# Last feed-forward put into the instruction plan, scan layers ordered batch by batch

**Profiler page.** The page is one execution under the profiler, slowest core; times in us unless marked ns, Lnnn a source line. Parts: engine busy times, 40 slices in busy tenths (PEclk is TensorE's granted clock), DMA queues, the critical chain, the costliest instruction groups (busy, mean ns, idle before and its releaser), DMA issues.

```text
span 2508.4 us, 36460 instructions
## 1 busy us (share of the span) xinstructions
PE 2336.4 (93%) x13236; PEld 1286.0 (51%) x13240; DVE 1417.8 (57%) x3164; ACT 1195.8 (48%) x2271; POOL 501.3 (20%) x634
## 2 busy tenths in 40 slices
PE   7887789999899999999999999999968999999998
PEld 6654555545455554555555555555534444444443
DVE  7755897857666675777777777777831111111101
ACT  5663577545556465565656665576741110011000
POOL 4431222312213122131313132223220000000000
PEclk7788899999999999999999999999998999999999
DMA  5000323202202012131302132213140000010000
GB/s 172 1 1 1 111 89 120 96 26 71 73 28 93 27 59 79 57 97 34 122 25 96 35 113 78 83 56 101 40 144 17 0 17 0 0 50 0 17 0 17
DMA packets 90182, 140.88 MB, mean 56 GB/s; under 512 B 8464, under 2 KB 63760, under 8 KB 89232
## 3 DMA queue, kind: packets, MB, share of 16 engines
q1 hardware_dynamic: 90016, 138.71, 16.8%
HBM read 81.93 MB, written 52.56 MB: 54 GB/s over the span
## 4 chain that ended last, share of the span: by engine, by line
PE 58%; issue 26%; DVE 6%; DMA 4%; ACT 3%; POOL 1%; SPq 1%; POOLq 0%; ACTq 0%; DVEq 0%
PE ps L1410 10%; PE ps L1370 8%; PE ps L1355 7%; PE ps L1389 6%; PE ps L1243 5%; PE ps L1425 5%; PE ps L1324 3%; PE ps L1329 3%; DMA scr_q<-big 3%; PE ps L1434 2%; PE ps L1457 2%; PE ps L1335 2%; ACT big L1674 1%; PE ps L1277 1%; DVE peaks L2114 1%
## 5 line engine op out<-in xcount | busy, mean ns | idle before, releaser
L2114 DVE TENSOR_REDUCE peaks<-ps 128x4 f32<-128x512 f32 x960 | 629.2, 684 | 286.9 <-PE ps L1324 167.1
L1674 ACT ACTIVATE big<-ps 128x512 f32<-128x512 f32 x960 | 548.6, 601 | 389.9 <-PE ps L1355 277.4
L1857 POOL TENSOR_SCALAR_AFFINE_SELECT big<-big 128x512 f32<-128x512 f32 x384 | 250.1, 665 | 1060.5 <-ACT big L1674 1060.2
L1222 PE MATMUL ps<-xt,big 128*128 128x512 f32 x896 | 390.7, 599 | 3.4 <-ACT xt L1533 3.4
L1355 PE MATMUL ps<-big 99*128 99x512 bf16 (+3 forms) x1536 | 349.5, 307 | 28.0 <-ACT big L1674 24.8
L1410 PE MATMUL ps<-big,xt 128*128 128x512 f32 (+1 forms) x768 | 295.9, 497 | 0.7 <-ACT xt L1695 0.7
L1222 PEld LDWEIGHTS ps<-xt,big 128*128 128x128 f32 x896 | 172.0, 192 | 220.0 <-issue 220.0
L1370 PE MATMUL ps<-big,vs 128*32 128x512 f32 (+3 forms) x3072 | 246.8, 449 | 8.6 <-POOL big L1857 8.4
L1663 ACT ACTIVATE ps<-cbf 128x512 f32<-128x512 bf16 x384 | 230.2, 602 | 33.4 <-DVE peaks L2114 28.6
L2098 DVE TENSOR_TENSOR big<-ps,t 128x512 f32<-128x512 f32 x56 | 38.8, 692 | 363.4 <-ACT t L1558 363.4
L1558 ACT ACTIVATE t<-ps 128x512 f32<-128x512 f32 x56 | 33.4, 597 | 356.4 <-PE ps L1222 356.4
(11 more groups left out here) (219 smaller groups left out, 2804.6 us busy)
## 6 DMA issues: line engine op xcount, KB each, us to landing
big<-scr_q SPq DMA_DIRECT2D x96, 384.0 KB, 4.0
scr_q<-big SPq DMA_DIRECT2D x48, 384.0 KB, 3.0
scr_q<-big SPq DMA_DIRECT2D x48, 256.0 KB, 2.9
big<-scr_k SPq DMA_DIRECT2D x48, 192.0 KB, 3.3
big<-in_ffn_gu SPq DMA_DIRECT2D x14, 512.0 KB, 8.0
scr_q<-big SPq DMA_DIRECT2D x48, 128.0 KB, 3.3
big<-in_attn_w SPq DMA_DIRECT2D x3, 1536.0 KB, 6.5
scr_k<-big SPq DMA_DIRECT2D x12, 384.0 KB, 2.5
```

The lines of the kernel that those rows point to most:

```text
L1222: mm = pe.matmul(ps[:, 2 * (m % 2) + k, :], w(c, m), xt[:, c, :], start=(c == 0), stop=(c == DC - 1))
L1674: act.activation(probs[:, i * S:(i + 1) * S], bank_of("exp", g, i), ACT.Exp, scale=1.0 / 16 if attn_of(n) == 1 else 0.25).then_inc(made["p ...
L1857: pool.affine_select(block_, block_, [[0, GQ], [1, P]], ALU.is_ge, zero, base=0, channel_multiplier=-1).then_inc(made["cut"], 1)
L2114: dve.tensor_reduce(to, blocks, AX.X, ALU.max, negate=True).then_inc(made["negmax"], 1)
```

**Old kernel.**

- time, median of 3: 2504.58 us (2501.6 to 2505.21)
- the profiled execution: 2510.19 us, span 2508.4 us
- TensorE (PE) busy: 2336.4 us, 93%
- VectorE (DVE) busy: 1417.8 us, 57%
- ScalarE (ACT) busy: 1195.8 us, 48%
- GpSimd (POOL) busy: 501.3 us, 20%
- mean granted TensorE clock: 0.957 of full speed

**Reference program.**

```python
x = L0_attn_x                                  # (4, 512, 512)
x = ln(x + scan_model(x))      # width 64, 4 layers: norm, silu, complex decay scan over rows, norm, 64-256-64 silu MLP
x = ln(x + fp4_product(x))     # bf16 product with dequantised 4-bit weights
x = ln(x + attention1(x))      # 32 heads of 16, 8 key heads, rope, causal softmax
x = ln(x + gated_ffn1(x))      # silu(x1) * x2, inner width 512
x = ln(x + attention2(x))
x = ln(x + experts(x))         # base product + top 2 of 8 rank-16 experts
x = ln(x + attention3(x))
# the last feed-forward, inner width 1792:
nx = x * rsqrt(mean(x * x) + 1e-5) * ln_w
x = ln(x + (silu(nx @ gate_w.T) * (nx @ up_w.T)) @ down_w.T)
```

**Change tried.** The last feed-forward becomes items of the plan, unrolled, with its own names (`x3`, `gate3`, `up3`, `down3`). The scaled rows, their transposes and the first four of 14 gate and up tiles of its first batch are dealt among the last attention unit; the scaled rows and transposes of each next batch stand ahead of the down products of the one before. Two of the seven weight pieces are loaded inside the last attention. Silu is computed from tanh on ScalarE and two VectorE operations. Normalisation and store go tile by tile of 128 rows. The scan layers are planned one batch after the other, batch 0 first, with batch 0's rows prepared for attention ahead of batches 1 to 3; the simulation keeps one queue per operation and batch for them. Two of the layers' buffers move out of the region that the probabilities use, so that the first `exp` waits for the first batch alone. The shift of the softmax is transposed over 96 columns, of which 24 rows are used, as before. The product of probabilities and values stays in two pieces.

```diff
+    if n == NIT - 1:
+        third = third_ffn(2 * NB)
+        at = third.index((0.86, ("gate3", 2 * NB, 0, 0)))
+        spread(44, 52, third[:at])
+        dealt += [(place * UNITS / 11, ("load_gu", k)) for k, place in enumerate((46.5, 68.5))]
+        third = third[at:third.index((0.86, ("gate3", 2 * NB, EARLY3, 0)))]
+        spread(60, 87, third)
     return sorted(dealt, key=lambda d: d[0])
...
-def layer(l, batches):
+def layers(q):
     items = []
-    for q in batches:
-        items += [("hln", l, q, 0), ("th", l, q, 0)]
-    for q in batches:
-        items += [("mod", l, q), ("hm", l, q), ("hln", l, q, 1), ("th", l, q, 1)]
-    for q in batches:
+    for l in range(NL):
+        items += [("hln", l, q, 0), ("th", l, q, 0), ("mod", l, q), ("hm", l, q), ("hln", l, q, 1), ("th", l, q, 1)]
         items += [("f", l, q, 0), ("f", l, q, 1), ("hd", l, q)]
-    return items
...
+EARLY3 = 4
+def third_ffn(n):
+    items = [(0, ("rms3", n))] + [(0.45, ("x3", n, c)) for c in range(DC)]
+    for m in range(M3):
+        items += [(0.86, ("gate3", n, m, c)) for c in range(DC)] + [(0, ("silu3", n, m))]
+        items += [(0.86, ("up3", n, m, c)) for c in range(DC)] + [(0, ("glu3", n, m))]
+    return items
...
-        return [("exp_full", k), ("pv_full", (n - 1, int(k[1] > 3))) if n else ("ut", (NL, NB - 1, 0))]
+        return [("exp_full", k), ("pv_full", (n - 1, int(k[1] > 3))) if n else ("y_full", ("l", 0, TJ - 1))]
...
-        for l in range(NL):
-            for item in layer(l, range(NB)):
-                self.put(item)
+        for item in layers(0):
+            self.put(item)
...
         for q in range(1, NB):
-            self.put(("hln", NL, q, 0))
-            self.put(("th", NL, q, 0))
-            if q == 1:
-                for item in four_bit(1):
-                    self.put(item)
+            for item in layers(q) + (four_bit(q) if q == 1 else []):
+                self.put(item)
         maxes = []
         for p in range(NIT * NPAIR):
...
+        for n in range(2 * NB, NIT):
+            items = [item for _, item in third_ffn(n)]
+            if n == 2 * NB:
+                items = items[items.index(("gate3", n, EARLY3, 0)):]
+            else:
+                items = items[1 + DC:]
+            for item in items:
+                self.put(item)
+            if n + 1 < NIT:
+                self.put(("rms3", n + 1))
+                for c in range(DC):
+                    self.put(("x3", n + 1, c))
+            for j in range(TJ):
+                for m in range(M3):
+                    self.put(("down3", n, j, m))
+                self.put(("y", "f", n, j))
+                self.put(("fin", n, j))
...
+        if kind == "pv" and item[1] == 8 * (NIT - 1) - 1 and item[2:] != (0,):
+            plan.append(("load_dn2",))
+        if kind == "pv" and item[1] == 8 * NIT - 1 and item[2:] != (0,):
+            plan.extend(("load_gu", k) for k in range(2, M3 // 2))
...
-        shp = sb("shp", [P, 2, TJ, 3, 8], BF16)
+        shp = sb("shp", [P, 2, 168], BF16)
+        parts3 = [shp[:, k, 0:96].rearrange("p (q s h) -> p q s h", q=TJ, s=3) for k in range(2)]
...
-        g = t1[:, 0:0 + 512], t2[:, 0:512]
-        wgu = big1[:].rearrange("p (c k n) -> p c k n", c=DC, k=2)
+        halves, tanhs = (t1[:, 0:512], t2[:, 0:512]), (rest[:, 0, :], rest[:, 1, :])
+        wgu = big1[:].rearrange("p (g c k n) -> p g c k n", g=M3 // 2, c=DC, k=2)
...
-        hf = [big1[:, 8192 + 512 * q:8704 + 512 * q] for q in range(3)] + [flat_ct[:, 0:512]]
+        hf = [big1[:, 8192:8704], wf[:, 2048:2560], wf[:, 2560:3072], flat_ct[:, 0:512]]
...
-            def load_x(st, b):
-                sp.wait_ge(sem["x_done"], st.x_ready(b))
-                for n in ("m_act", "m_full"):
-                    sp.wait_ge(sem[n], st.at(n, b - 1, DC) if b else st.at(n, 0, 0))
-                sp.dma_start(xa[:], x[:, b * TJ:(b + 1) * TJ, :]).then_inc(sem["xa_in"], 16)
...
+            def load_gate_up(k):
+                sp.wait_ge(made["exp_full"], counted("exp_full", 8 * NIT - 5 + 2 * min(k, 2), UNITS - 1))
+                if k > 2:
+                    sp.wait_ge(made["pv_full"], counted("pv_full", 8 * NIT - 1, 1))
+                for way in range(2):
+                    sp.dma_start(wgu[:, k, :, way, :], ins["ffn3_gu"][way, :, :, 256 * k:256 * (k + 1)]).then_inc(w_gu[k], 16)
+            def load_down_end():
+                sp.wait_ge(made["pv_full"], counted("pv_full", 8 * (NIT - 1) - 1, 1))
+                sp.dma_start(wdn2, ins["ffn3_down"][12 * P:].rearrange("(m p) n -> p m n", p=P)).then_inc(dn2_in, 16)
+            def store(n, j):
+                sp.wait_ge(made["fxn"], counted("fxn", n, j))
+                sp.dma_start(out[n % NB, j * P:(j + 1) * P, :], x_rows(n, j)).then_inc(done, 16)
...
-            st = ffn3
-            wait_made(sp, "pv_full", 8 * NIT - 1, 1)
-            sp.dma_start(wdn2, ins["ffn3_down"][12 * P:].rearrange("(m p) n -> p m n", p=P)
-                         ).then_inc(w_gu[FF3 // 256 - 1], 16)
-            gu = ins["ffn3_gu"]
-            for lo in range(0, FF3, 256):
-                for k in range(2):
-                    sp.dma_start(wgu[:, :, k, lo:lo + 256], gu[k, :, :, lo:lo + 256]).then_inc(w_gu[lo // 256], 16)
-            for b in range(NB):
-                wait_made(sp, "xn", "d", 2 * NB + b)
-                load_x(st, b)
-            outv = out.rearrange("b (j p) d -> p b j d", p=P)
-            for b in range(NB):
-                sp.wait_ge(sem["x_done"], st.at("x_done", b, 1))
-                sp.dma_start(outv[:, b], x[:, b * TJ:(b + 1) * TJ, :]).then_inc(done, 16)
-            sp.wait_ge(done, 16 * NB)
...
-            def gated(st, tiles, gate, up, ht, down):
-                with pe.Fori(0, NB) as b:
-                    turn_x(st, b)
-                    pe.wait_ge(sem["m_act"], st.at("m_act", b, DC))
-                    for m in range(tiles):
-                        if m % 2 == 0:
-                            pe.wait_ge(w_gu[m // 2], 48 if m >= tiles - 2 else 32)
-                        pe.wait_ge(sem["s_dve"], st.at("s_dve", b, max(0, m - 1)))
-                        for k, w in enumerate((gate, up)):
-                            for c in range(DC):
-                                mm = pe.matmul(ps[:, 2 * (m % 2) + k, :], w(c, m), xt[:, c, :],
-                                               start=(c == 0), stop=(c == DC - 1))
-                        mm.then_inc(sem["s_full"], 1)
-                    pe.wait_ge(sem["s_dve"], st.at("s_dve", b, tiles))
-                    for j in range(TJ):
-                        m_wait(st, b, DC + j)
-                        for m in range(tiles):
-                            mm = pe.matmul(mbank(j), ht[:, m, j * P:(j + 1) * P], down(m),
-                                           start=(m == 0), stop=(m == tiles - 1))
-                        mm.then_inc(sem["m_full"], 1)
...
-                    mm = pe.transpose(bank16("shift", p)[0:24, q * P:(q + 1) * P],
-                                      shp[:, p % 2, q].rearrange("p s h -> p (s h)"), identb)
+                    mm = pe.transpose(bank16("shift", p)[0:96, q * P:(q + 1) * P], shp[:, p % 2, 24 * q:24 * q + 96], identb)
...
+            def turn_rows3(n, c):
+                pe.wait_ge(made["xs"], counted("xs", n))
+                bank = bank_for("x3", n, c)
+                turn_tiles(bank, lambda j: xa[:, j, c * P:(c + 1) * P]).then_inc(made["x3_full"], 1)
+            def gate3(n, m, c, kind, way, full):
+                if c == 0:
+                    pe.wait_ge(made["x3"], counted("x3", n, DC - 1))
+                    pe.wait_ge(w_gu[m // 2], 32)
+                    bank_for(kind, n, m)
+                mm = pe.matmul(bank_of(kind, n, m), wgu[:, m // 2, c, way, m % 2 * P:(m % 2 + 1) * P], xt[:, c, :],
+                               start=(c == 0), stop=(c == DC - 1))
+                if c == DC - 1:
+                    mm.then_inc(made[full], 1)
+            def down3(n, j, m):
+                if m == 0:
+                    pe.wait_ge(made["h3"], counted("h3", n, M3 - 1))
+                    pe.wait_ge(weights["ffn3"], 32)
+                    pe.wait_ge(dn2_in, 16)
+                    bank_for("down3", n, j)
+                mm = pe.matmul(bank_of("down3", n, j), ht3[:, m, j * P:(j + 1) * P], wdn[:, m, :] if m < 12 else wdn2[:, m - 12, :],
+                               start=(m == 0), stop=(m == M3 - 1))
+                if m == M3 - 1:
+                    mm.then_inc(made["y_full"], 1)
...
-            def gated_batch(st, b, tiles):
-                xt_out(st, b, xt, lnw)
-                for m in range(tiles):
-                    act.wait_ge(sem["s_full"], st.at("s_full", b, m + 1))
-                    act.wait_ge(sem["s_dve"], st.at("s_dve", b, max(0, m - 1)))
-                    act.activation(g[m % 2], ps[:, 2 * (m % 2), :], ACT.Silu).then_inc(sem["s_act"], 1)
...
-                    wait_made(act, "ut", NL, NB - 1, 0)
```

(131 more changed lines are left out.)

517 lines of the change are left out of this document (233 added, 284 removed).

**After the run.** Run time went down by 2.8%.

| | time, median | runs | ratio to before |
|---|---|---|---|
| before | 2503.57 us (2501.6 to 2505.21) | 4 | |
| changed | 2435.47 us (2427.07 to 2439.78) | 4 | 0.9724, interval 0.9697 to 0.9752 |

The account below looks back on a forecast made before the run. TensorE was taken to bound most of the kernel, but not its two ends. The terms 28 + 25 + 6 + 2 = 61 us, taken from 2504.6 us, gave 2444 us, with 2412 to 2474 us as the range.

Parts of the forecast that it names:

- Front: Scan layers ahead of attention: batch 0 first fills about a third of TensorE's 78 us idle, with some low-clock time, 28 us.
- Turn to the feed-forward: From last attention to last feed-forward: wait vanishes, 21 us, and moved tiles fill idle time, 4 us; 25 us.
- the gap: Before the last feed-forward: TensorE idle 17 us, 21 us with the transposes, all of it to vanish.
- the moved tiles: Four gate and up tiles inside the last attention: mostly lengthen it by what they take off later; 4 us gained.
- Between the batches: Last feed-forward, between batches: waits before the transposes, 6.9 us, pass under the products; 6 us with the hand-over of banks.
- End: After the last residual sum, 10.1 us: one tile instead of four is normalised and stored, 2 us.
- Transposes and loops: The softmax shift's transpose over 96 columns and the unrolled loops: taken as nothing.
- The way to the other side: Layers' long chain interleaves badly, half of PSUM held; attention starves, stalls exceed both gains, about 2530 us; slower given 0.04.

**Why the total was near and its terms were not.**

The kernel took 2435.5 us, 68 us less than before; in a second comparison it gained 60 us. 2444 us had been forecast, 61 us less, from four terms. Only the sum came near, and that is luck: the errors of the terms cancel.

**Main cause.** The last feed-forward was put into the plan instead of looping behind it. From the 81st of the 96 groups of heads to the end the profiles show 823.1 us before and 778.5 us after, 45 us less. With the front put back as it was, the kernel took 2446.2 us against 2499.9 us, 54 us less (48 to 64 by its interval); the wider transposes of the softmax shift are in these 54 us too. The front by itself, in the kernel before, gave 2490.7 us against 2501.3 us: 10 us (6 to 14). The wider transposes gave 4 us side by side (2440.6 against 2444.9 us), 9 us at most by an estimate from the traces; less than 2 us of it lie in the 45 us already. Together 59 to 64 us, beside 60 and 68 us measured.

**Front, forecast 28 us, measured 10 us: a step that failed.** It was argued that a third of TensorE's idle 78 us would be filled. None was: 78.5 us idle up to 400 us before, 82.5 us with the new front alone. A single batch's layers are a chain through VectorE, GpSimd, ScalarE and TensorE, and TensorE's wait for the scan's last operation rose from 3.5 to 11.2 us when the batches went through one after the other. What batch 0 gained by being first (max tiles 24 us earlier, the first group 17 us) was partly paid by the other batches' layers, whose last product now starts at 278 us among the attention instead of at 193 us. What was left is the clock: up to the 41st group TensorE is idle for 98.1 us before and 97.2 us with the new front, but busy for 941.0 and 927.4 us with the same products, at a mean granted clock of 0.93 and 0.95. Between 160 and 240 us it is 0.96 instead of 0.79.

**Turn to the feed-forward, forecast 25 us (21 for the gap, 4 for the moved tiles), measured about 17 us: the price of the gap was left out.** The last dense product ended at 1871.1 us and the first gate product began at 1891.9 us; in the changed kernel nothing lies between them, 20.8 us. The cause of the wait was known in part: with the copy of the rows moved ahead of the weights in the old kernel, the wait of 14.66 us fell to 8.52 us, and in the rest VectorE finished the last normalisation before it scaled the rows. The four moved tiles took 27.5 us (64 records at 0.43 us) from the end. But the last two units of attention grew by 31.1 us, from 166.9 to 198.0 us. The kernel without the moved tiles divides this: 17.4 us come from them, and as they shorten the end by 22.2 us, they gain 4.8 us, as forecast. The other 13.7 us come with the squares, scaled rows and transposes that moved from the gap into attention (and four products that stayed there), and the forecast had nothing for them: 27.5 + 20.8 - 31.1 = 17 us.

**Between the batches, forecast 6 us, measured about 21 us: the largest miss upwards.** Only the waits named before the old transposes were counted. From the last down product to the first gate product of the next batch passed 5.9 us at the first two boundaries and 4.5 us at the third, in which the transposes themselves and a third wait lie; the 1.5 us wait ahead of the down products was not counted at all. Now the transposes take 1.75 us in the place of that wait: 5.9 + 5.9 + 4.5 + 3 x 1.5 - 3 x 1.75 = 16 us. With the rows planned behind the down products in the changed kernel 9.7 us came back. The other 5 us are the clock. The 224 gate and up records of a batch took 98.3, 98.1, 98.0 and 96.4 us in the loop and 96.3 us in the plan; in each of the first three the granted clock was 0.50 for some 2 us and 0.56 to 0.76 for 2 more.

The fourth batch shows what the silu had to do with it, which the forecast did not price. ScalarE loaded a table for silu and another for the copies in the first three batches, and none ahead of the fourth, whose code stands behind the loop. There TensorE waited 0.34 us for the first copies instead of 1.78 us, and the clock stayed at 1.00; it is the same in all three profiles with the loop:

```profile
2349.95 1.23 PE L1208 MATMUL ps<-ident,r 128*128 128x128 f32 x8 [0.34 <-ACT xt L1533]
2352.03 10.13 PE L1222 MATMUL ps<-xt,big 128*128 128x512 f32 x23 [0.86 <-ACT xt L1533]
```

So at each of the first two boundaries the table load goes with 1.4 us of wait and 1.7 us of clock, about 6 of the 21 us. That silu from tanh alone, in the old loop, would give them was not run.

**End, forecast 2 us, measured 4 us.** From the last residual sum to the end 10.1 us before and 6.0 us after, as one tile is normalised and stored instead of four.

By the profiles the part behind the last group of heads became 75.7 us shorter: 27.5 us of moved tiles, 20.8 us of gap, 16 and 5 us at the boundaries, 4 us at the end, and 2 us in smaller waits. The last two units of attention became 31.1 us longer, which leaves 45 us. Against the forecast the front came out 18 us lower and the turn 8 us lower, the boundaries 15 us and the end 2 us higher; the transposes added 4 us where nothing was forecast.

**Transposes and loops, taken as nothing.** Side by side, all five executions with 96 columns took less time than all five with 24, 2440.6 against 2444.9 us by the medians. A transpose lasts 219 ns in both; but around four of them with 24 columns TensorE loses 0.19 us more, 48 times. What the unrolled loops cost was not isolated.

**The way to the other side**, attention starved by the long chain of the layers, did not come: idle time up to 400 us grew by 4 us and the first group still came earlier.

**What to carry to other kernels.**

Count a boundary between loop rounds from the last product of one to the first of the next, with the transposes and table loads in it, look at the granted clock behind it, and look for a second wait inside the round that the moved work can cover; the sum of named waits was a third of what could be had. Work moved into a stage that is already bound by TensorE brings most of its time with it: 22 us taken from the end made attention 17 us longer, and the small work that closed a gap of 21 us lengthened attention too. Price both sides. Ranking one item of several ahead shortens its own way but takes its neighbours out of the waits of its chain, so idle time up to a fixed moment is not a budget that it can fill. A sum that comes near does not confirm its terms: compare them one by one.

**What the runs showed of the hardware.**

- Moving ScalarE's silu to tanh took table loads out of the boundaries. Before, one stood between the transposes and the copies that released them in the first three batches; the first copy began 1.30 us after the load did, and most of TensorE's 1.78 us wait is this:

```profile
2041.83 1.28 ACT L1533 ACT_TABLE_LOAD   x1 [47.08 <-PE ps L1208]
...
2043.13 1.27 ACT L1533 ACTIVATE xt<-ps,lnw 128x512 f32<-128x512 f32 x2
...
2043.87 1.24 PE L1208 MATMUL ps<-ident,r 128*128 128x128 f32 x8 [1.78 <-ACT xt L1533]
```

  The Trainium skill, page "ScalarE: Activation LUTs", section "What ACT_TABLE_LOAD costs", gives 1283 ns for the load and about 1380 ns of drain beside it. The load agrees (1283 ns in each of the loads here); the drain does not show where ScalarE had been idle for 47 us.
- The granted clock of TensorE fell behind these boundaries. In the 5.9 us ahead of the first gate product TensorE was busy for 2.3 us, with waits of 0.99, 1.78 and 0.86 us; then, at full use again, it ran at the lower level (0.50), and from 2050 us at 1.00:

```profile
2045.96:2048.00 2.04, 2.04 (x3) 1.01 (x4) 0.00 (x0) 1.17 (x1) 0.00 (x0) 0.50 0.50 193
2048.00:2050.00 2.00, 2.00 (x5) 0.81 (x4) 0.00 (x0) 0.00 (x0) 0.00 (x0) 0.66 0.83 328
```

  At the third boundary, with waits of 0.98, 0.34 and 0.86 us, it stayed at 1.00, and so it did in the changed kernel with the rows planned late, behind a wait of 1.20 us.
- The number of columns of a bf16 transpose did not change its duration, 219 ns with 24 and with 96, but the time around it: between products of 128 columns, four transposes cost TensorE 0.64 us with 24 columns and 0.45 us with 96.
- Executions with the same instruction order differ by more than their stages behind attention do. Two kernels that are the same up to the 81st group reached it at 1685.3 and 1668.2 us, while five profiles of kernels with the same last part agree in it to 0.1 us. In the middle of the first, four units of attention took 133.2 to 134.5 us at a granted clock of 0.96 to 0.97; in the second the same four took 130.2 to 131.2 us at 0.99 to 1.00. A comparison of two single profiles can be off by this much in such a stage.
